# A 16-batch decoder layer: head, full slots and tail of the program laid out as call sequences of their own

## What was changed

All stages, operations and tile shapes stay. The one order per engine that was filtered by live stages becomes four parts: the preparation, a ramp written call by call for slots -2 to 2, one sequence for slots 3 to 13, and a drain written call by call for slots 14 to 18. The three rings get explicit lists of uses for ramp and drain. In the ramp the nine steps of each weight's quantisation stand singly between other calls, where they were in groups of three or nine; calls may cross the borders of slots. The full slots have the same calls in another order on all five engines. GpSimd's fills of mask_t, aV, move_a, move_x and xV come after VectorE's last step of the preparation (diag_ready) and count on a semaphore of their own, large; the other constants make 16 marks, and the masks and the first v wait for large.

```diff
-MISC_ORDER = ["hT1", "hT0", "q", "down", "A.mT", "k", "X.xT", "v", "gate0", "up0", "gate1", "up1", "A.out",
-              "A.att", "K0", "A.o", "V0", "X.out", "K1", "X.att", "V2", "X.mT", "A.xT", "X.o", "V1", "A.q"]
+MISC_ORDER = ["hT1", "hT0", "q", "down", "A.mT", "X.xT", "k", "gate0", "up0", "v", "gate1", "up1", "A.out",
+              "A.att", "K0", "A.o", "V0", "X.out", "K1", "X.att", "V2", "X.o", "A.xT", "X.mT", "V1", "A.q"]
...
-        def run(eng, prep, after, slot):
+        def run(prep, ramp, slot, drain):
             prep()
-            for i in range(-2, B + 3):
-                slot(Batch(None, i))
-                after(i)
+            ramp()
+            for i in range(FIRST, LAST + 1):
+                slot(Batch(i))
+            drain()
...
         # GpSimd, prep
-                for tile in (ident, identb, causal4, shift_a, move_x, move_a, negeye):
+                for tile in (ident, identb, causal4, shift_a, negeye):
                     pool.memset(tile[:], 0.0).then_inc(consts, 1)
-                pool.memset(mask_t_i[0:H], 0).then_inc(consts, 1)
...
-                pool.memset(aV[:], 1.0).then_inc(consts, 1)
-                pool.memset(xV[:], 1.0).then_inc(consts, 1)
+                pool.wait_ge(diag_ready, 2)
+                pool.memset(mask_t_i[0:H], 0).then_inc(large, 1)
+                pool.memset(aV[:], 1.0).then_inc(large, 1)
+                for tile in (move_a, move_x):
+                    pool.memset(tile[:], 0.0).then_inc(large, 1)
+                pool.wait_ge(large, 4)
+                for tile in (move_a, move_x):
+                    pool.affine_select(out=tile[:], in_=tile[:], compare_op=ALU.not_equal, fill=1.0, base=-H,
+                                       pattern=[[0, H], [-1, S]], channel_multiplier=1).then_inc(large, 1)
+                pool.memset(xV[:], 1.0).then_inc(large, 1)
+                pool.wait_ge(large, 7)
...
         # VectorE, ramp (before: masks(), bias_out, then all 18 steps of weights 0 and 1, then max_self)
+                q_lo(at[-2], at[0])
+                bias_out()
+                k_lo(at[-2], at[0])
+                quant_weight(0, 0)
+                masks()
+                quant_weight(0, 1)
...
+                quant_weight(0, 7)
+                q_lo(at[-1], at[1])
+                max_self(at[-1], at[0], 0)
...
         # TensorE, ramp
+                bias_self(at[-1], 0)
+                front(at[-1], at[1], "q")
+                scores_self(at[-1], at[0], 0)
...
         # TensorE, slot
-                if p:
-                    pv_cross(i, p, 0, 0)
-                    pv_cross(i, p, 0, 1)
-                if a:
-                    turned_self(i, a, 0)
-                if fr:
-                    front(i, fr, "v")
-                if f:
-                    miscs.wait_taken(pe, i, "X.xT")
-                    pe.nop(nofuse=True)
-                    gate_up(i, f, "gate", 0)
+                gate_up(i, f, "gate", 0)
+                turned_self(i, a, 0)
+                gate_up(i, f, "up", 0)
+                front(i, fr, "v")
+                scores_cross(i, c, 0)
+                pv_self(i, a, 0)
+                pv_cross(i, p, 0, 0)
+                pv_cross(i, p, 0, 1)
+                pv_cross(i, p, 0, 2)
...
```

More of the change, by code:

```diff
@@ L44, with uses @@
 HEAD_PAIRS = [(8 * g + n, 8 * g + 4 + n) for g in range(BIG) for n in range(GH)]
+def uses(text):
+    out = []
+    for use in text.split():
+        slot, label = use.split(":")
+        out.append((slot if slot.isalpha() else int(slot), label))
+    return out
+SCORE_IN = uses("-1:A0 -1:A1 -1:A2 -1:A3 0:A0 0:A1 0:A2 0:A3 0:X0 0:X4 0:X1 0:X5 0:X2 0:X6 0:X3 0:X7 0:X8 0:X12 0:X9 0:X13 "
+             "0:X10 0:X14 0:X11 0:X15 1:A0 1:A1 1:A2 1:A3 1:X0 1:X4 1:X1 1:X5 1:X2 1:X6 1:X3 1:X7 1:X8 1:X12 1:X9 1:X13 "
+             "1:X10 1:X14 1:X11 1:X15 2:A0 2:A1 2:A2 2:A3 2:X0 2:X4 2:X1 2:X5 2:X2 2:X6 2:X3 2:X7 2:X8 2:X12 2:X9 2:X13 "
+             "2:X10 2:X14 2:X11 2:X15")
@@ L51 @@
[L51 to L67, removed]
+MISC_IN = uses("prep:wq prep:bq -2:q once:bo -2:k -2:v -1:q -1:k -1:A.mT -1:K0 -1:V0 -1:A.out -1:K1 -1:A.att -1:A.o -1:V2 "
[5 rows of a table added]
+MISC_OUT = uses("14:hT1 14:K0 14:hT0 14:down 14:X.xT 14:A.mT 14:gate0 14:up0 14:A.out 14:gate1 14:up1 14:A.att 14:A.o 14:V0 "
[4 rows of a table added]
@@ L80, in round, with __sub__ @@
     def round(self, per, plus=0):
-        n = per * (self.c // 2) + plus
-        return n if self.k is None else self.k * per + n
+        return per * (self.c // 2) + plus
     def __add__(self, n):
-        return Batch(self.k, self.c + n)
+        return Batch(self.c + n)
+    def __sub__(self, n):
+        return Batch(self.c - n)
     @property
@@ L90, in par, with steady, __init__ @@
         return self.c % 2
[L93 to L100, removed]
-class Ring:
[L107 to L118, removed]
-    def at(self, slot, label):
[L122 to L128, removed]
+def steady(order):
+    return [(i, label) for i in range(FIRST, LAST + 1) for label in order]
+class Ring:
+    def __init__(self, uses, full, taken):
+        self.full, self.taken = full, taken
+        self.places = {use: n for n, use in enumerate(uses)}
+        assert len(self.places) == len(uses)
+    def at(self, slot, label):
+        n = self.places[slot.c if isinstance(slot, Batch) else slot, label]
+        return n % 2, n // 2
     def wait_free(self, eng, slot, label, after=()):
-        bank, _ = self.at(slot, label)
-        need = {}
-        for x, more in [(label, 0)] + [(x, 1) for x in after]:
+        bank, before = self.at(slot, label)
+        need = {bank: before}
+        for x in after:
             p, before = self.at(slot, x)
[L137 to L141, removed]
+            need[p] = max(need.get(p, 0), before + 1)
+        for p, count in need.items():
+            if count > 0:
                 eng.wait_ge(self.taken[p], count)
@@ L500, in _, with drain @@
+            def drain():
+                put_xk(at[15])
+                put_xq(at[14], at[15])
+                get(at[15], xk_dram, xK, xk_out, xk_in, xpv_done)
+                get(at[15], xq_dram, xQ, xq_out, xq_in, xpv_done)
+                store(at[11])
+                store(at[12])
+                store(at[13])
+                store(at[14])
+                store(at[15])
+            run(prep, ramp, slot, drain)
             for s in y_out:
@@ L612, in _, with ramp @@
-            run(pool, prep, after, slot)
+            def ramp():
+                diagonal(at[-1], at[0], 0, False)
+                diagonal(at[-1], at[0], 1, False)
+                diagonal(at[-1], at[0], 2, False)
+                diagonal(at[-1], at[0], 3, False)
+                residual(at[0])
+                residual(at[1])
+                power(0, at[0])
+                shifts(0, at[0])
+                diagonal(at[0], at[1], 0, False)
+                diagonal(at[0], at[1], 1, False)
+                diagonal(at[0], at[1], 2, False)
+                diagonal(at[0], at[1], 3, False)
+                keep_x1(at[0])
+                residual(at[2])
+                power(0, at[1])
+                shifts(0, at[1])
+                diagonal(at[0], at[0], 0, True)
+                diagonal(at[0], at[0], 1, True)
+                keep_x1(at[1])
+                diagonal(at[1], at[2], 0, False)
+                diagonal(at[1], at[2], 1, False)
+                diagonal(at[0], at[0], 2, True)
+                diagonal(at[0], at[0], 3, True)
+                diagonal(at[1], at[2], 2, False)
+                diagonal(at[1], at[2], 3, False)
+                power(0, at[2])
+                shifts(0, at[2])
+                diagonal(at[1], at[1], 0, True)
+                diagonal(at[1], at[1], 1, True)
+                diagonal(at[1], at[1], 2, True)
+                keep_x1(at[2])
+                power(1, at[0])
+                diagonal(at[2], at[3], 0, False)
+                diagonal(at[2], at[3], 1, False)
+                diagonal(at[1], at[1], 3, True)
+                residual(at[3])
+                diagonal(at[2], at[3], 2, False)
+                diagonal(at[2], at[3], 3, False)
+                power(0, at[3])
+                shifts(0, at[3])
+                keep_x1(at[3])
+                diagonal(at[2], at[2], 0, True)
+                diagonal(at[2], at[2], 1, True)
+                diagonal(at[2], at[2], 2, True)
+                power(1, at[1])
+                diagonal(at[2], at[2], 3, True)
@@ new lines, in slot @@
+            def slot(i):
+                a = i + 1
+                c = i + 0
+                ct = i - 1
+                ft = i - 3
+                diagonal(i, a, 0, False)
+                diagonal(i, a, 1, False)
+                diagonal(i, a, 2, False)
+                diagonal(i, a, 3, False)
+                residual(a)
+                power(0, a)
+                power(2, ft)
+                shifts(0, a)
+                shifts(2, ft)
+                keep_x1(a)
```

(207 more changed lines are left out.)

1542 lines of the change are left out of this document (1106 added, 436 removed), and 9 rows, old and new, of tables (MISC_IN, MISC_OUT).

## What the kernel has to compute

```python
x = _layernorm(x + attn(x, Wq, bq, Wk, bk, Wv, bv, Wo, bo, W_cross, shift_weights, gate))  # causal, 16 heads of 16
x = _layernorm(x + xattn(x, ctx, ctx, mask, w_q, w_k, w_v, w_o))                            # 112 queries, 375 keys
x = _layernorm(x + ffn(x, w_gate, w_up, w_down))
...
# attn: scores = (g * (Q W_cross) K' + (1 - g) * Q (M K)') / 4, M = shift weights by lag; softmax; V; Wo
# xattn: masked softmax(Q K' / 4) V Wo
def fp4_quant_dequant(x):            # blocks of 16, grid 0 0.5 1 1.5 2 3 4 6
    scale = jnp.maximum(jnp.max(jnp.abs(xb), axis=-1, keepdims=True) / 6.0, 1e-12)
    return _GRID[jnp.searchsorted(_MID, jnp.abs(xb / scale))] * jnp.sign(xb) * scale
def fp4_linear(x, w):
    return jnp.einsum('bsk,nk->bsn', fp4_quant_dequant(x), fp4_quant_dequant(w))
# ffn: fp4_linear(silu(fp4_linear(x, w_gate)) * fp4_linear(x, w_up), w_down)
```

## Baseline

| | |
|---|---|
| measured | 711.29 us, median of 3 (710.65 to 711.88) |
| profiled execution | 709.58 us, of which the span is 707.8 us |
| TensorE busy (matmul) | 605.7 us, 86% |
| VectorE busy | 539.2 us, 76% |
| ScalarE busy | 291.4 us, 41% |
| GpSimd busy | 211.8 us, 30% |

### One profiled run, no edit

One profiled execution on the slowest core, in us unless ns is written; L12 is line 12 of the kernel. 1 busy time (PEld: TensorE's weight loads), 2 busy tenths in 40 slices (PEclk: granted clock), 3 DMA queues, 4 the chain that ended last, 5 costly groups with the idle time before them and its releaser, 6 DMA issues.

```text
span 707.8 us, 16166 instructions
## 1 busy us (share of the span) xinstructions
PE 605.7 (86%) x5682; PEld 385.0 (54%) x5682; DVE 539.2 (76%) x1555; ACT 291.4 (41%) x717; POOL 211.8 (30%) x286
## 2 busy tenths in 40 slices
PE   0567677879899999999999999999999999997874
PEld 0444444545656565656666666656665665554442
DVE  8674768769588787969696969696969697979563
ACT  0123234445445444454544544544444454542310
POOL 8021232141415151414242423333241415122000
PEclk9868688999999999999999999999999999998976
DMA  6343425150425252424243434343433424130000
GB/s 172 109 138 106 131 58 157 45 169 20 139 66 156 65 155 60 136 66 133 76 122 96 104 111 107 107 108 113 110 113 85 136 73 128 33 103 2 7 7 6
DMA packets 64464, 67.78 MB, mean 96 GB/s; under 512 B 11696, under 2 KB 55936, under 8 KB 64384
## 3 DMA queue, kind: packets, MB, share of 16 engines
q1 hardware_dynamic: 64384, 66.75, 33.2%
HBM read 39.72 MB, written 27.00 MB: 94 GB/s over the span
## 4 chain that ended last, share of the span: by engine, by line
DVE 43%; PE 40%; issue 13%; ACT 2%; DMA 1%; SPq 1%; DVEq 0%; POOL 0%; POOLq 0%
PE misc L1313 13%; DVE junk L926 5%; PE prob L1253 5%; PE misc L1305 4%; DVE qt L831 3%; PE xpv L1294 3%; DVE amax L918 3%; DVE qt L825 3%; PE score L1239 3%; DVE qt L833 3%; PE misc L1374 3%; DVE qt L835 3%; PE prob L1248 2%; DVE qt L828 2%; PE apv L1282 2%
## 5 line engine op out<-in xcount | busy, mean ns | idle before, releaser
L926 DVE CUSTOM_DVE_ANT_0 junk<-score,maskbias 112x375 bf16<-112x375 f32 x256 | 130.0, 545 | 59.8 <-PE score L1239 57.1
L568 POOL TENSOR_TENSOR rstd<-veps,half 112x1 f32<-112x1 f32 x48 | 30.0, 625 | 346.3 <-DVE veps L987 346.3
L655 ACT ACTIVATE xP<-prob 128x448 f32<-128x448 f32 (+1 forms) x192 | 94.9, 539 | 87.1 <-PE prob L1253 69.1
L1313 PE MATMUL misc<-wguT,xqT 128*112 128x352 f32 x256 | 87.4, 466 | 0.8 <-ACT xqT L618 0.5
L563 POOL TENSOR_TENSOR move_a<-mT,negeye 16x448 bf16<-16x448 f32 x64 | 61.4, 976 | 79.7 <-ACT mT L618 79.7
L563 POOL TENSOR_TENSOR move_x<-mT,negeye 16x448 bf16<-16x448 f32 x64 | 58.6, 932 | 48.3 <-ACT mT L618 48.3
L1313 PEld LDWEIGHTS misc<-wguT,xqT 128*112 128x112 f32 x256 | 43.7, 177 | 24.6 <-issue 3.4
L1374 PE MATMUL misc<-wdT,hqT 128*112 128x256 f32 x192 | 53.9, 428 | 1.5 <-ACT hqT L618 1.5
L1253 PE MATMUL prob<-move_x,shift_x 128*128 128x448 bf16 x192 | 54.1, 364 | 0.0
L1239 PE MATMUL score<-xK,xQ 64*128 64x375 f16 x256 | 43.1, 332 | 11.7 <-DVE xmax L926 9.7
L1294 PE MATMUL xpv<-xP,xV 128*32 128x112 f32 (+1 forms) x1536 | 50.3, 263 | 0.5 <-ACT xP L655 0.4
(11 more groups left out here) (163 smaller groups left out, 1139.9 us busy)
## 6 DMA issues: line engine op xcount, KB each, us to landing
xk_dram<-xk_parts SPq DMA_DIRECT2D x64, 192.0 KB, 3.1
xK<-xk_dram SPq DMA_DIRECT2D x16, 768.0 KB, 4.5
ctxT_s<-in_ctxT SPq DMA_DIRECT2D x16, 375.0 KB, 5.2
aq_dram<-aq_parts SPq DMA_DIRECT2D x64, 64.0 KB, 3.1
ak_dram<-ak_parts SPq DMA_DIRECT2D x64, 64.0 KB, 2.1
aQ<-aq_dram SPq DMA_DIRECT2D x16, 256.0 KB, 2.8
aK<-ak_dram SPq DMA_DIRECT2D x16, 256.0 KB, 3.0
xq_dram<-xq_parts SPq DMA_DIRECT2D x64, 64.0 KB, 2.1
```

Source lines behind the costliest of these rows:

```text
L655: act.activation(xP[0:KEYS[c], g % 2, c], prob[m][0:KEYS[c], 0:GH * S].rearrange("p (h q) -> p h q", h=GH), ACT.Exp).then_inc(probs.taken[ ...
L926: dve.tensor_tensor_reduce(junk[:, m], score[m][0:S, 0:SC], maskbias[:], 1.0, -3.0e38, ALU.add, ALU.max, xmax[:, b.par, h:h + 1]).then_inc ...
L1313: mm = pe.matmul(misc[m][0:rows_, 0:cols], actT(c), weightT(c), start=(c == 0), stop=(c == DT - 1))
```

## On the chip

Run time went down by 6.6%.

The changed kernel takes 664.5 us (median of 4, 661.05 to 664.84) against 710.97 us (median of 4): a ratio of 0.934, 95% interval 0.931 to 0.937, or 46.5 us less. The forecast was 688 us with a range of 672 to 703. The profiled execution of the changed kernel is its quickest, 661.05 us with a span of 659.2 us; that of before took 709.58 us with a span of 707.8 us. So the two traces differ by 48.6 us, 2.1 more than the medians: the traced execution was 3.5 us quicker than the median in the changed kernel and 1.4 in the kernel before.

The account below looks back on a forecast made before the run. TensorE was taken to bound the full slots, and waits in order the stretches before and after. Gains of 3 + 9 + 5 + 4 + 4 = 25 us took 711.3 to 686, shaded to 688 us, range 672 to 703.

Parts of the forecast that it names:

- What bounds the kernel: Full slots, 180 to 583 us: TensorE busy 385.5 of 403 us, so reordering returns at most 17.5; elsewhere it waits in order.
- The start: Preparation: TensorE's first product waits until 17.06 us for VectorE steps as long as GpSimd's fills; moving large fills later saves 3 us.
- The ramp: Head after the start: reordering recovers 9 of 24.7 us idle from 20 to 100 us, and 5 of 15.3 up to 180.
- Spreading the weight steps: Head: splitting weight quantisation lets first self-attention maxima go earlier; with other reordering, 9 us back from 20 to 100 us.
- The full slots: Eleven full slots: the new order gains 0.35 us each, 4 us, since only a twentieth is idle.
- The tail: Last batches: they remain one dependent chain; 4 of 23 us idle are recovered.
- The way to the other side: Full slots: one more exposed wait, 2.3 us per slot, cancels 25 us; 2.5 gives 713; slower by over 0.2%: 0.10.
- The fills' delay to the masks and the first v: Head: moved fills now delay the masks and first v, so the forecast is shaded from 686 to 688 us.

## Review

### Why the forecast had the direction and missed the size

The forecast was faster by 25 us, shaded to 23, to 688 us in a range from 672. Measured were 46.5 us, 664.5 us. **The main cause is the head of the program: with the new preparation and ramp alone, and old full slots and tail, the kernel took 681.8 us against 713.0, 31.2 us less, two thirds of the gain.** The new order of the full slots alone took 697.8 us, 15.2 us less. Against the traces, the forecast's terms fell short by 10.8 us after the first product of the head (14 against 24.8), by 8.5 in the full slots, by 3.5 at the start and by 0.8 in the tail. Step by step:

- *What bounds the kernel: TensorE in the full slots, waits in order before them.* Right as far as idle time goes: in the full slots TensorE was idle for 17.3 of 404.2 us, in the head for 40.9 us after its first product. But TensorE's busy time was taken as fixed, and it was not: it fell by 13.0 us over the kernel (605.7 to 592.7) with the same operations.
- *The start: 3 us, since a two-column step of VectorE lasts as long as GpSimd's fill beside it.* The mechanism was right, the term too small. There were three such steps, of 3.52, 4.30 and 2.65 us; beside no large operation of GpSimd they took 0.32, 0.29 and 0.17. The first product moved from 17.1 to 10.5 us. Only one of the three was looked at. Of the 6.5 us the time shows 4 to 5, good to 2 to 3 us: late fills alone took the kernel before from 713.0 to 708.3 us, early fills in the changed kernel cost 4.2 us. The Trainium skill, "SBUF — State Buffer", section "Who interferes with whom", says that a VectorE instruction in a two-port mode and a GpSimd instruction lock each other out whole, and that one with two SBUF inputs contends with a GpSimd instruction that reads SBUF, not with one that only writes it. By that rule, the trace agrees on all three steps and on the one that was spared: the cast waited through two fills, the two-input product through two selects, which read, while the same product took 0.29 us beside the fill of aV, which only writes.
- *The ramp: 9 + 5 = 14 us back of the idle time from 20 to 180 us.* The step that failed: it had 14 us, and after the first product the head lost 24.8 us: 18.3 of TensorE's idle time, and 6.5 of its busy time, as the same products ran at a mean granted clock of 0.93 instead of 0.86. The sum counted idle time alone and had no term for the clock, although the forecast had named the 0.77 of the stretch from 20 to 100 us. The busy time of these 1,004 products follows the clock from execution to execution. With the old order of calls in the head they took 123.4, 126.3 and 126.7 us at 0.86, 0.84 and 0.82; with the new order 116.9, 118.7 and 121.4 us at 0.93, 0.90 and 0.88. TensorE was idle for 40 to 44 us in the first three and for about 22 us in the others. So the slower products are a second price of this head, beside the waits. That less idle time is what raised the clock fits these six, but is not shown: with the weight steps gathered again TensorE was idle for 32 us and the products still took 117.8 us at 0.90.
- *Spreading the weight steps lets the first maxima go earlier; TensorE stood 4.67 us for them.* The mechanism was right, and no larger single part was found. With all steps gathered again in the changed kernel the first self-attention maxima came 5.9 us later and the kernel took 671.6 instead of 664.3 us, 7.3 more (good to 3). Without any weight steps the kernel before lost 17.8 us and the changed one 8.3, so they cost 9.5 us less in the new ramp (good to 4). The forecast had 9 us for this and all other reordering up to 100 us. The delay of 5.9 us was not absorbed by idle time behind it: it was still 6.6 us two slots later. The steps themselves also took less of VectorE in the new head: leaving them out took 46.6 us off its busy time in the old head and 38.5 in the new.
- *The rest of the head.* Of 31 us, 4 to 5 go to the fills and 7 to 10 to the weight steps. The remaining 16 to 20 us are what is left for the order of all other calls and the clock. That is a difference, not a run of its own: with no weight steps in either kernel the new head still reached slot 3 21.6 us sooner, of which 6.5 us are the earlier first product. The traces name one wait that went, 4.9 us for the bank of the last query product ahead of turned weights. The wait of 6.1 us for the transfer of aK before the first scores went too, but TensorE now stands 5.1 us in that place for the second batch's input, so little came of it. Which calls matter most stays open.
- *The full slots: 4 us, a twentieth being idle.* Mis-sized by a factor of three. The traces show 12.5 us (13.6 with the new slots alone) against 4. It lies under the bound of 17.5 us, but the bound holds only for a fixed busy time: idle fell from 17.3 to 8.8 us, and busy from 386.95 to 382.97 us at a clock of 1.00 in both. VectorE's busy time there fell by 10.0 us as well, a part for which the forecast had no term. With two uses of the misc banks swapped, in all slots of the kernel before, it took 707.3 instead of 711.2 us. The wait for VectorE's residual add only moved from a product to a transpose (9.4 and 9.6 us), while VectorE's busy time in the full slots fell by 9.0 us and TensorE's by 3.7. VectorE's step that normalises x went from 1,066 to 404 ns, and in the changed kernel it takes 457. Other steps grew, as the last one of quantising h (490 to 725 ns). What makes the full slots shorter is thus not settled: removed waits, or which of VectorE's steps wait beside GpSimd's.
- *The tail: 4 us.* In line with 4.8 us in the traces; no run tested it alone.
- *The way to the other side, one more wait in each new slot.* (At 2.5 us per slot its own sum gives 713.8 us, not 713.) It didn't come: the new slots took 35.6 us each instead of 36.75, after the old head as after the new.
- *The fills' delay to the masks and the first v, for which the forecast was raised by 2 us.* The fills ended at 21.2 us; VectorE stood 0.6 us for them before the masks, and nothing in TensorE's waits of the changed kernel names them. So nothing calls for these 2 us.

### What to carry to other kernels

A head that is listed by dropping the calls of absent stages from the steady order is worth an order of its own: here two thirds of the gain of a full re-ordering lay in 181 of 708 us, and spreading one-off work of VectorE step by step between the calls that others wait for was worth some 7 us of it. Price idle time of TensorE in such a stretch with the clock: read the granted clock beside the busy time, and ask what the same products take at the higher level. Where large operations run on GpSimd, look for short VectorE steps of a microsecond or more beside them, all of them, in the full slots too. And when an order changes, compare each engine's busy time and not only its idle time, before a gain is put down to a wait.

### What was not expected of the hardware

- Steps of VectorE on two columns took 3.52 and 2.65 us beside GpSimd's fills, ten times and more what they take alone (0.32 and 0.17 us).
- VectorE's step that normalises x, 112x256, took 1,066 ns on average in the full slots of the kernel before and 404 with the two bank uses swapped.
- Executions of one kernel on one chip differed by up to 5.1 us in step with the clock: the kernel before took 710.2 us at a mean granted clock of 0.943 and 715.3 us at 0.932, ten executions, and the rest lay between.
- A group's busy time changed with order while its mean did not. The products of the turned cross-attention probabilities in the stretch from 220 to 541 us, of before and then of after (busy us, mean ns):

```profile
L1248 PE MATMUL prob<-xQ,xK 64*128 64x112 f16 x424 | 23.3, 210 | 0.0
```

```profile
L1955 PE MATMUL prob<-xQ,xK 64*128 64x112 f16 x432 | 19.5, 209 | 0.0
```

That more of their time falls under that of a neighbour in the new order is a reading of these two rows, not tested. It does not account for the 4 us of busy time gone from the full slots: over all eleven slots other groups grew (the product xpv from xP of 128 rows from 21.4 to 23.5 us), and with the two bank uses swapped in the kernel before TensorE's busy time fell by 3.7 us while these products stayed at 29.0 us.
